# A Perceiver layer on 8 cores: the first base piece multiplied as fp32, the experts' products moved, the low rows copied earlier

### What does this kernel compute?

```python
h_in = layernorm(x)                                   # per token, D = 2048
base_out = h_in @ W_base.T + b_base                   # 2048 x 2048
probs = softmax(h_in @ W_router.T)                    # 8 experts
combine = top-2 of probs, divided by their sum
h = einsum('nd,erd->ner', h_in, A)                    # rank 16 per expert
expert_out = einsum('ner,eor->no', h * combine[:, :, None], B) * 2.0
x = x + base_out + expert_out
```

### What does the change do?

b0 is no longer split. ScalarE keeps an fp32 copy of the first four blocks of the turned activations (`x32`), and TensorE multiplies b0 as fp32 straight from its slot, half of it between the two halves of the experts' down products and half behind them. The counts of the split pieces are one less from there on (`splits`), and the transfer that reuses b0's slot (b7) waits for TensorE. The turning of `hw` moves from b4 to b3, its split from b6 to b4 (its high part from ScalarE to VectorE), `add_lora` from b6 to b4. The warming pairs stay only at b2 and b3. At the end TensorE does all of b7's high products first; the low rows are then complete and ScalarE copies them while b7's lows are multiplied for 64 rows only.

```diff
@@ -69,7 +69,9 @@
 MOMENTS_LATE = (2, 2, 4)
 
 
-FOLD_H_AT, TURN_HW_AT, SPLIT_HW_AT, ADD_LORA_AT = (AT["b", 0, 0] + late for late in (0, 4, 6, 6))
+TURN_HW_AT, SPLIT_HW_AT, ADD_LORA_AT = (AT["b", 0, 0] + late for late in (3, 4, 4))
+UNSPLIT = AT["b", 0, 0]
+LAST = AT["b", OUT_CH - 1, PIECES - 1]
 CHUNKS = [(s, g) for g in range(GROUPS) for s in "kqv"] + [("o", c) for c in range(CH)] + [("b", c) for c in range(OUT_CH)]
 
 OPEN_AT = {**{AT["o", c, 1]: c for c in range(CH - 1)}, AT["o", 2, 2]: CH - 1}
@@ -229,6 +233,10 @@
         def weight_ring(i):
             return ring(CTX_PIECES + i)
 
+        def splits(i):
+
+            return i + 1 - (i > UNSPLIT)
+
         def extra_parts(n):
 
             if n == AW_PIECES:
@@ -249,9 +257,11 @@
             for r in range(CTX_PIECES + len(ORDER)):
                 slot, _ = ring(r)
                 before = r - RING
-                if before >= CTX_PIECES:
-
-                    sp.wait_ge(w_ready, before - CTX_PIECES + 1)
+                if before == CTX_PIECES + UNSPLIT:
+                    sp.wait_ge(w_used, UNSPLIT + 1)
+                elif before >= CTX_PIECES:
+
+                    sp.wait_ge(w_ready, splits(before - CTX_PIECES))
                 elif before >= 0:
 
                     sp.wait_ge(ctx_odd if before % 2 else ctx_even, before // 2 + 1)
@@ -352,6 +362,12 @@
                 act.wait_ge(raw_in[slot], count)
                 act.activation(w[:, i % SLOTS, 0, part], raw[:, slot, part], ACT.Copy).then_inc(w_hi_ready, 1)
 
+            def keep_fp32():
+
+                act.wait_ge(xT_ready, 4 + 1)
+                act.activation(x32, ps[:, OWN_TURN[0], 0:4 * NQ].rearrange("p (k t) -> p k t", k=4), ACT.Copy)\
+                   .then_inc(x32_ready, 1)
+
             def split_extra(n):
                 act.wait_ge(extra_in[n], 16)
                 high, _, source = extra_parts(n)
@@ -381,7 +397,7 @@
 
                     act.wait_ge(out_summed, c + 1)
                 else:
-                    act.wait_ge(w_used, len(ORDER))
+                    act.wait_ge(low_summed, 1)
                 for part in out_parts(c):
                     act.activation(low_rows[:, c, part], ps[NQ:P, BANK["b", c], part], ACT.Copy).then_inc(low_ready, 1)
 
@@ -518,10 +534,8 @@
             for i in range(3, len(ORDER)):
                 if i in HURRY:
                     split_first_half(i)
-                if i == SPLIT_HW_AT:
-                    act.wait_ge(hw_turned, 1)
-                    act.activation(hwT[:, 0, :], ps[:, HW_BANK, 0:NQ], ACT.Copy).then_inc(hwT_ready, 1)
-                split(i)
+                if i != UNSPLIT:
+                    split(i)
                 for step, g in after.get(i, ()):
                     step(g)
                 if i == first_b - 1:
@@ -534,9 +548,10 @@
                         normalise_own(c)
                     for n in range(CH):
                         own_high(n)
-                if i == first_b:
+                    keep_fp32()
+                if i == first_b + 1:
                     split_extra(AW_PIECES)
-                if i == first_b + 1:
+                if i == first_b + 2:
                     store_h_parts()
                 if i == first_b + 3:
                     load_table(ACT.Exp)
@@ -625,7 +640,7 @@
 
                 slot, _ = weight_ring(i)
                 part = HALVES[1] if i in HURRY else slice(0, PIECE)
-                dve.wait_ge(w_hi_ready, i + 1)
+                dve.wait_ge(w_hi_ready, splits(i))
                 dve.tensor_tensor(w[:, i % SLOTS, 1, part], raw[:, slot, part], w[:, i % SLOTS, 0, part].bitcast(fp32),
                                   ALU.subtract).then_inc(w_ready, 1)
 
@@ -696,6 +711,8 @@
 
             def store_out(c):
 
+                if c == OUT_CH - 1:
+                    dve.wait_ge(w_used, len(ORDER))
                 for n, part in enumerate(out_parts(c)):
                     dve.wait_ge(low_ready, c + n + 1)
                     dve.tensor_tensor(x[0:NQ, columns(c)][:, part], low_rows[:, c, part], ps[0:NQ, BANK["b", c], part],
@@ -760,11 +777,14 @@
             for i in range(3, len(ORDER)):
                 if i in HURRY:
                     split_first_half(i)
+                if i != UNSPLIT:
+                    split(i)
                 if i == SPLIT_HW_AT:
+                    dve.wait_ge(hw_turned, 1)
+                    dve.tensor_copy(hwT[:, 0, :], ps[:, HW_BANK, 0:NQ]).then_inc(hwT_ready, 1)
                     dve.wait_ge(hwT_ready, 1)
                     dve.tensor_tensor(hwT[:, 1, :], ps[:, HW_BANK, 0:NQ], hwT[:, 0, :].bitcast(fp32), ALU.subtract)\
                        .then_inc(hwT_ready, 1)
-                split(i)
                 for s, g in after.get(i, ()):
                     s(g)
                 if i == first_b - 1:
@@ -868,7 +888,7 @@
 
             def halves(i):
 
-                whole = (w_hi_ready, i + 1), (w_ready, i + 1)
+                whole = (w_hi_ready, splits(i)), (w_ready, splits(i))
                 if i not in HURRY:
                     return ((range(KP), *whole),)
                 first = (half_hi_ready, HURRY[i] + 1), (half_ready, HURRY[i] + 1)
@@ -958,6 +978,28 @@
                     for k in steps:
                         ins = pe.matmul(ps[:, BANK[s, c], :], lhs(j * KP + k), w[:, i % SLOTS, part, columns(k)],
                                         start=opens and k == 0, stop=closes and k == KP - 1)
+                return ins
+
+            def narrow_low(i):
+
+                s, c, j = ORDER[i]
+                for steps, _, arrived in halves(i):
+                    pe.wait_ge(*arrived)
+                    for k in steps:
+                        ins = pe.matmul(ps[0:NQ, BANK[s, c], :], own3[:, j * KP + k, 0, :],
+                                        w[:, i % SLOTS, 1, columns(k)], start=False, stop=k == KP - 1,
+                                        skip_group_check=True)
+                return ins
+
+            def from_raw(i, steps):
+
+                s, c, j = ORDER[i]
+                slot, count = weight_ring(i)
+                pe.wait_ge(x32_ready, 1)
+                pe.wait_ge(raw_in[slot], count)
+                for k in steps:
+                    ins = pe.matmul(ps[0:NQ, BANK[s, c], :], x32[:, k, :], raw[:, slot, columns(k)],
+                                    start=False, stop=False)
                 return ins
 
             def own_tokens(i, lhs, last):
@@ -1080,7 +1122,7 @@
 
                     for kt in range(KT):
                         if kt == AW_KP:
-                            own_pass(i, own_x3, 0)
+                            from_raw(i, range(KP // 2))
                         pe.wait_ge(xT_ready, (5 + kt // 4) if kt < AW_KP else 8)
                         pe.wait_ge(extra_ready, 1 + kt // AW_KP)
                         ins = pe.matmul(ps[:, LORA, 0:2 * AW], own_x3(kt), aw[:, kt, :, :].rearrange("p h c -> p (h c)"),
@@ -1103,17 +1145,22 @@
                         last_chunk(i)
                 else:
 
-                    if i < len(ORDER) - 1:
+                    if i == UNSPLIT:
+                        from_raw(i, range(KP // 2, KP)).then_inc(w_used, 1)
+                        fold_h()
+                    if i + 1 < LAST:
                         own_pass(i + 1, own_x3, 0)
+                    if i == LAST:
+                        own_pass(i, own_x3, 0, closes=True).then_inc(low_summed, 1)
+                        narrow_low(i).then_inc(w_used, 1)
+                    elif i != UNSPLIT:
+                        own_pass(i, own_x3, 1).then_inc(w_used, 1)
                     if i == TURN_HW_AT:
                         pe.wait_ge(hw_ready, 1)
                         pe.transpose(ps[:, HW_BANK, 0:NQ], h, ident[0:NQ, 0:NQ]).then_inc(hw_turned, 1)
                     if i == ADD_LORA_AT:
                         add_lora()
-                    own_pass(i, own_x3, 1, closes=i == len(ORDER) - 1).then_inc(w_used, 1)
-                    if i == FOLD_H_AT:
-                        fold_h()
-                    if i < ADD_LORA_AT - 1:
+                    if UNSPLIT + 1 < i < ADD_LORA_AT:
 
                         keep_warm(2, OWN_TURN[0], own_att(0), att[:, 0:4, :, :].rearrange("p k h t -> p (k h t)"))
                 if i < 2:
```

More of the change, by code:

```diff
@@ L162, in perceiver_layer @@
         h_parts = work[:, 6, 0:2 * AW]
+        x32 = work[:, 5, 0:KP * NQ].rearrange("p (k t) -> p k t", k=KP)
         ps = ctx.enter_context(nc.psum_tensor("ps", [P, 8, COLS], fp32))
@@ L191, in perceiver_layer @@
         xn_turned, xT_hi_ready, xT_ready = sem("xn_turned"), sem("xT_hi_ready"), sem("xT_ready")
+        x32_ready, low_summed = sem("x32_ready"), sem("low_summed")
         extra_hi_ready, extra_ready, lora_done = sem("extra_hi_ready"), sem("extra_ready"), sem("lora_done")
```

### Where does the old version spend its time?

The page is one execution under the profiler, slowest core; times in us unless marked ns, Lnnn a source line. Parts: engine busy times, 40 slices in busy tenths (PEclk is TensorE's granted clock), DMA queues, the critical chain, the costliest instruction groups (busy, mean ns, idle before and its releaser), DMA issues.

```text
span 297.0 us, 2983 instructions; the slowest of 8 cores (295.9 to 297.5 us)
## 1 busy us (share of the span) xinstructions
PE 248.2 (84%) x1093; PEld 172.8 (58%) x1093; DVE 221.1 (74%) x207; ACT 204.1 (69%) x209; POOL 12.0 (4%) x31
## 2 busy tenths in 40 slices
PE   0006997699979999899997999979998879898994
PEld 0003443247758888678884787857855545556773
DVE  1334471469878987979678787886967999879995
ACT  2365844216788995968877759776686685869971
POOL 8300000021000000000000000000000000000000
PEclk9999999989999999999999999999999999999999
DMA  7999999999999999999999999999999999999941
GB/s 187 294 333 337 351 331 345 332 346 342 336 341 341 327 349 330 339 337 344 327 346 343 335 348 334 348 341 314 334 348 345 343 312 328 329 352 339 349 163 35
DMA packets 13718, 95.45 MB, mean 321 GB/s; under 512 B 1720, under 2 KB 1864, under 8 KB 2312
## 3 DMA queue, kind: packets, MB, share of 16 engines
q1 hardware_dynamic: 13488, 95.23, 95.2%
q10 hardware_dynamic: 152, 0.02, 0.0%
q0 software_dynamic: 64, 0.01, 0.0%
HBM read 95.00 MB, written 0.26 MB: 321 GB/s over the span
## 4 chain that ended last, share of the span: by engine, by line
DMA 38%; PE 31%; DVE 18%; ACT 10%; issue 2%; SPq 0%; DVEq 0%; ACTq 0%
DMA raw<-ctx_pieces 13%; DMA raw<-ow_pieces 13%; DVE w L629 13%; DMA raw<-qkv_pieces 12%; PE ps L927 11%; PE ps L932 6%; ACT w L353 5%; PE ps L959 5%; ACT ctx_space L335 2%; PE ps L854 2%; PE ps L840 2%; PE ps L846 1%; DVE aw L636 1%; PE ps L895 1%; ACT xn L485 1%
## 5 line engine op out<-in xcount | busy, mean ns | idle before, releaser
L629 DVE TENSOR_TENSOR w<-raw,w 128x2048 fp32r<-128x2048 f32 (+1 forms) x72 | 159.5, 2229 | 29.1 <-ACT w L353 28.7
L353 ACT ACTIVATE w<-raw 128x2048 fp32r<-128x2048 f32 (+1 forms) x72 | 133.7, 1867 | 28.5 <-DMA raw<-qkv_pieces 17.0
L927 PE MATMUL ps<-w,xT 128*128 128x512 f32 x256 | 66.3, 400 | 0.0
L959 PE MATMUL ps<-w,xT 128*128 128x512 f32 x192 | 51.9, 406 | 8.3 <-DVE w L629 6.6
L927 PEld LDWEIGHTS ps<-w,xT 128*128 128x128 f32 x256 | 48.6, 195 | 9.6 <-issue 0.9
L959 PEld LDWEIGHTS ps<-w,xT 128*128 128x128 f32 x192 | 33.8, 188 | 21.6 <-DVE w L629 12.6
L959 PE MATMUL ps<-w,att 128*128 128x512 f32 x120 | 33.0, 410 | 6.7 <-DVE w L629 6.3
L932 PE MATMUL ps<-w,xT 128*128 128x512 f32 x128 | 35.9, 402 | 0.4
L335 ACT ACTIVATE ctx_space<-raw,quant,inv_s 128x2048 uint8<-128x2048 f32 x8 | 16.8, 2098 | 25.7 <-DMA raw<-ctx_pieces 22.6
L959 PEld LDWEIGHTS ps<-w,att 128*128 128x128 f32 x120 | 21.0, 188 | 19.5 <-DVE w L629 12.5
L932 PEld LDWEIGHTS ps<-w,xT 128*128 128x128 f32 x128 | 24.1, 195 | 8.0 <-DVE w L629 3.7
(11 more groups left out here) (141 smaller groups left out, 194.7 us busy)
## 6 DMA issues: line engine op xcount, KB each, us to landing
raw<-qkv_pieces SPq DMA_DIRECT2D x48, 1024.0 KB, 17.0
raw<-ctx_pieces SPq DMA_DIRECT2D x16, 1024.0 KB, 17.3
raw<-ow_pieces SPq DMA_DIRECT2D x16, 1024.0 KB, 12.1
raw<-base_pieces SPq DMA_DIRECT2D x8, 1024.0 KB, 12.4
ctx_space<-aw_pieces SPq DMA_DIRECT2D x2, 544.0 KB, 8.0
x<-x_in SPq DMA_DIRECT2D x1, 1024.0 KB, 7.2
ctx_space<-expert_b_in SPq DMA_DIRECT2D x1, 512.0 KB, 9.3
out<-x SPq DMA_DIRECT2D x1, 128.0 KB, 2.3
```

The source lines that it names most:

```text
L353: act.activation(w[:, i % SLOTS, 0, part], raw[:, slot, part], ACT.Copy).then_inc(w_hi_ready, 1)
L629: dve.tensor_tensor(w[:, i % SLOTS, 1, part], raw[:, slot, part], w[:, i % SLOTS, 0, part].bitcast(fp32), ALU.subtract).then_inc(w_ready, 1)
L927: pe.matmul(rows, lhs(j * KP + k, part), w[:, slot, 0, columns(k)], start=j == 0 and k == 0 and part == 0, stop=False)
L959: ins = pe.matmul(ps[:, BANK[s, c], :], lhs(j * KP + k), w[:, i % SLOTS, part, columns(k)], start=opens and k == 0, stop=closes and k == K ...
```

### How fast was the old version?

| What | us |
|---|---|
| time, median of 3 runs (299.51 to 300.74) | 299.58 |
| span of the profiled execution, core 0 | 297.5 |
| spans of the eight cores | 295.9 to 297.5 |
| TensorE busy in 270 to 278 / 278 to 286 / 286 to 294 | 6.77 / 8.00 / 7.62 |
| VectorE busy in the same three stretches | 8.00 / 7.82 / 7.47 |
| ScalarE busy in the same three stretches | 8.00 / 6.50 / 4.51 |
| DMA share in the same three stretches | 1.00 / 0.97 / 0.07 |

### Did it help?

Faster: a run takes 0.63% less time than it did.

The changed kernel took 297.62 us, median of 6 runs (297.33 to 298.50), beside 299.61 us before: ratio 0.9937, 95% interval 0.9921 to 0.9952, about 1.9 us won. The prediction was 297.8 us in a range of 296.9 to 299.4.

A forecast was written before the change was run, and what follows sets the result against it. The prediction took VectorE's split of the last pieces as the limit: 299.6 - 1.5 (removed lows) - 0.4 (earlier copy) + 0.1 = 297.8 us, range 296.9 to 299.4.

The forecast's parts named there:

- VectorE sets the pace there: Last 27 us, eight base pieces: VectorE runs from piece to piece, 2.24 us for one piece's lows, with a backlog at the end.
- 1.5 us credited to the removed lows: End of the kernel: without the first piece's lows, the last lows end near 291.4 instead of 292.88, 1.5 us won.
- TensorE would keep up to within 0.2 us: TensorE over the base pieces: despite the added fp32 products it keeps up to within 0.2 us, experts' products sitting sooner.
- The fp32 products at 4.3 us: First base piece on TensorE: four fp32 products at 1.07 us cost 4.3 us, where 2.0 us of split products go.
- The warming pairs at 0.5 us each: TensorE between base pieces: three pairs of warming products go, about 1.5 us together.
- The copy of the low rows, 0.4 us: Between the last products and the additions: running the copy ahead of them gives 0.4 us more.
- The way to the slower side: End of the kernel: TensorE's queue or a lowered clock moves the end past the old one, 300.3 us; slower: 0.09.
- The feared lower clock: TensorE: a gap where warming products stood lowers its clock, part of the way to 300.3 us; slower: 0.09.
- The seventh later piece's transfer waiting for the fp32 products: DMA into the first piece's slot: this transfer waits for the fp32 products, but enough transfers are in flight.

### Why the prediction came out right in size, and where its main step fell short

The main cause of the 1.9 us is that two chains of nearly equal length ended the kernel, and the change shortened both. One is VectorE's work on the low parts of the last pieces, with two products behind it. The other is TensorE's queue behind the last piece's high parts: two high products, the experts' four up products, and the low products of the last two pieces, 3.5 us in a row. Counted from the moment the last piece can be read, the last addition started at 6.12 us before, in the middle of the eight cores. In four cores TensorE's queue stood last (6.00 to 6.05 us). In the other four, the three slowest among them, VectorE's last low did (6.18 to 6.67 us), and TensorE's weight load waited 0.32 to 0.58 us for it. Freeing VectorE alone (first piece as fp32) brought the lows from 4.83 to 3.46 us, all eight cores to 6.0 us, and a ratio of 0.9999 (0.9979 to 1.0018). Moving the experts' products alone gave 0.9996 (0.9977 to 1.0015). Both together gave 0.9950 (0.9932 to 0.9968), and with the new order of the last products and the earlier copy 0.9932 to 0.9937, the last addition at 4.23 us at full clock.

- "VectorE sets the pace there", and with it 1.5 us credited to the removed lows. As a reading of VectorE this was right: it stood last in four cores, and its lows did end 1.37 us earlier. What failed is that it was taken for the only limit. With the lows out of the way TensorE's queue still held the last addition back to 6.0 us, so the removed lows by themselves were worth 0.16 to 0.65 us in four cores, nothing in the other four, and nothing in the time. The 1.4 us came true only because the experts' four products, 0.93 us, had left the queue and the order of the last products was new.
- That TensorE would keep up to within 0.2 us, "since the experts' products now sit two pieces sooner": it held at full clock, where the last product ends 0.73 us after the last low in seven cores and 0.80 us in the eighth. It was priced as a cost avoided, and it was a condition for most of the gain. With those products put back late and all else changed, the kernel took 298.12 us (ratio 0.9972) and the last addition started at 5.01 us.
- The fp32 products at 4.3 us: 3.7 us by their chain, 0.93 us each. The record lengths of two neighbours overlap, so adding them up priced too high. The warming pairs at 0.5 us each: 0.46 us.
- The copy of the low rows, 0.4 us: right in the trace, from 0.46 us between last product and last addition to 0.04. The new end as a whole did more: with it the last addition starts 0.87 us sooner than without (4.23 for 5.10 us). Part of that is the copy; the rest is that the low products of the last piece but one are now done before the last highs and not behind them. In time the two kernels stand at 0.9932 and 0.9950, with intervals that overlap, so the times do not show the new end's worth by themselves.
- The way to the slower side, "TensorE becomes the queue behind which the last products stand": it was that queue already before the change, in four cores of eight. The feared lower clock came with the first profile (0.948 to 0.981) and not when the same kernel ran again (0.991 to 0.999), at nearly the same ratio. No run put the three missing warming pairs back, so what they cost or gave is open.
- The seventh later piece's transfer waiting for the fp32 products: no sign of it, the last piece could be read at 286.7 us in the middle of the cores, 287.1 before.

The sum hit 297.8 for 297.62, and its two terms nearly add up in the trace: 1.37 us for the lows (1.5 predicted) and 0.52 us for what stands between the last low and the last addition (0.4 predicted). The sum follows VectorE's chain, and that is the end only where TensorE's queue is not longer. In the middle of the cores before the change the two lay 0.1 us apart; nobody had measured that when the sum was made, and that part is luck of this schedule.

The Trainium skill, "TensorE: Matmul & The Clock Gate", section "Wait — 56ns, not 53.3ns?", gives 215.7 ns start to start for 512 columns at full clock. Four split products took 0.93 us here, 233 ns each, so the trace is 8% above it, and the trace's figure is the one used here. The Trainium skill, "FP8 and Floating Point Precision", section "TensorE Precision Notes", says that true fp32 takes four passes through the array: 0.93 us for an fp32 product beside 0.233 us for a split one agrees.

Left open: the parts' profiles do not all have the last piece landing at the same time (285.5 to 287.1 us, medians). The times of many runs do not follow it, and no run was made on its cause. How much of the 1.5 us between the unsplit piece alone (0.9999) and the unsplit piece with the experts' products sooner (0.9950) is real beyond the 0.92 us of the profiles is open too.

### What carries over to other kernels?

Where two engines are busy up to the end, walk the chain of waits back from the last instruction and write down, for each engine, how long the end would take if the others were free. A part that shortens one chain is worth only the distance to the next one, here 0.1 us, so price the parts together. What sits in an in-order queue behind the last event that arrives (other work, a copy, another piece's products) is the first to move ahead of it: four products moved two pieces sooner were worth 0.9 us in the profiles once the other chain was short. And look at every core: here the chain of one core showed TensorE last and that of its neighbour VectorE.

### What did the runs show of the hardware?

The changed kernel, run in two sessions, had granted clocks of 0.948 to 0.981 and of 0.991 to 0.999, both at ratios near 0.993 to before. In the first, stretches far from the change were also at 0.91 (100 to 200 us in the span of core 7), yet the slowest core's span was no longer (295.7 us both times): the transfers there ran at a DMA share of 1.00 either way, 338 and 339 GB/s. The end differed: the last product ended 4.48 us after the last piece could be read at the lower clock, in the middle of the cores, and 4.19 us at the full one.
